# Turning y, and most of z, by DMA as integer codes, in a two-block transformer kernel

### What is the reference?

```python
# block 1: language adapter, LayerNorm, quantized FFN 256 -> 1024 -> 256
h = relu(x @ W1[lang] + b1[lang]) @ W2[lang] + b2[lang]
z = layernorm(x + h) * gamma[lang] + beta[lang]
g = gelu(q8(z) @ tern(w1a) + b1a)
x = x + q8(g) @ tern(w2a) + b2a
# block 2: subject's linear layer, quantized FFN with a depthwise convolution of 3 taps over the tokens
y = x @ Wsubj[subject].T + bsubj[subject]
a = q8(y) @ tern(w1b)
c = tap0 * a[t-1] + tap1 * a[t] + tap2 * a[t+1] + convb
x = x + q8(silu(c)) @ tern(w2b)
```

### What was edited?

z from the third batch on and y of every batch are written as 16-bit codes (value + 128, read as a float16 of units 2^-24) and turned by a DMA transpose; the split scales that carry the bias go in the same transpose as z. The offset of the codes is taken back by a bias row and a column sum computed once (`low_row`, `bias_units`, `low_columns`, `low_copy`). The middle tap of the last hidden block is no longer summed on GpSimd in any batch but added by a second transposing matmul into PSUM. Of the four down tiles of block 2 ScalarE now scales all (the last batch apart), and GpSimd adds and the store writes pairs. Every engine's order of steps is a new one; the loads of the second block's weights, of the table and of the first four raw weights stand at other places.

```diff
+        zq = [sb(f"zq{k}", [P, 2 * KD + 2, P], U16) for k in range(2)]
+        zqT = [sb(f"zqT{k}", [P, 2 * KD + 2, P], U16) for k in range(2)]
+        Z0 = 2
-        ry = sb("ry", [P, TB, D])
-        yT = [sb(f"yT{k}", [P, KD, S], BF16) for k in range(2)]
+        ry = sb("ry", [P, TB, D], U16)
+        ryT = [sb(f"ryT{k}", [P, TB, KD, P], U16) for k in range(2)]
+        def turned(b):
+            return KH - 2 if b == B - 1 else KH - 1
...
+            def transpose_z(b, p):
+                sp.wait_ge(s_rz, pair(b, p))
+                sp.wait_ge(s_qc, pair(b, p))
+                if b > Z0:
+                    sp.wait_ge(s_up, tile(b - 1, 2 * p + 1))
+                sp.dma_start_transpose(zqT[p][:, :, :], zq[p][:, :, :].rearrange("p n c -> p (n c)")).then_inc(s_zqT[p], 16)
+            def transpose_y(b):
+                sp.wait_ge(p_ry[0], b + 1)
+                sp.wait_ge(p_ry[1], b + 1)
+                wait(sp, p_up, KH * (b - 1))
+                sp.dma_start_transpose(ryT[b % 2][:, :, :, :].rearrange("p k j c -> p (k j) c"),
+                                       ry[:, :, :].rearrange("p k d -> p (k d)")).then_inc(p_yT, 16)
...
-            def lead_q(b):
-                act.wait_ge(p_yT, b + 1)
-                wait(act, p_up, KH * (b - 1))
-                act.activation(yT[b % 2][:, :, :], bank16(bank_y(b, 0), F16).rearrange("p (k s) -> p k s", k=KD),
-                               ACT.Copy, bias=-OFFSET).then_inc(p_yTe, 1)
...
-                pool.tensor_tensor(c[:, 2 * q:2 * q + 2, :], c[:, 2 * q:2 * q + 2, :],
-                                   mid[q % 2][:, :, :], ALU.add).then_inc(p_sum, 1)
+                pool.tensor_tensor(c[:, 2 * q:2 * q + n, :], c[:, 2 * q:2 * q + n, :],
+                                   mid[q % 2][:, 0:n, :], ALU.add).then_inc(p_sum, 1)
...
-            def add2(b, k):
-                pool.wait_ge(p_part, 2 * b + k // 2 + 1)
-                pool.tensor_tensor(tokens(b)[:, k, :], tokens(b)[:, k, :], down[:, k // 2, :], ALU.add).then_inc(p_o[k], 1)
+            def add2(b, p):
+                pool.wait_ge(p_part[p], 2 * b + 2)
+                n = PAIR * b + p
+                pool.tensor_tensor(xs[:, n, :, :], xs[:, n, :, :], down2_out[:, 2 * p:2 * p + 2, :], ALU.add) \
+                    .then_inc(p_o[p], 1)
...
-                dve.tensor_tensor(apad[:, f, 1:S + 1], bank(BANK_U[(KH * b + f) % 3]), dqb[b % 2][:, :], ALU.mult) \
-                    .then_inc(p_a, 1)
+                dve.scalar_tensor_tensor(out=apad[:, f, 1:S + 1], in0=bank(BANK_U[(KH * b + f) % 3]),
+                                         scalar=low_up[:, f:f + 1], in1=dqb[b % 2][:, :],
+                                         op0=ALU.add, op1=ALU.mult).then_inc(p_a, 1)
...
-            def transpose_y(b):
-                pe.wait_ge(p_ry[0], b + 1)
-                pe.wait_ge(p_ry[1], b + 1)
-                r16 = ry[:, :, :].bitcast(F16)
-                for k in range(TB):
-                    for j in range(KD):
-                        c = (j * TB + k) * P
-                        ins = pe.transpose(bank16(bank_y(b, 0), F16)[:, c:c + P],
-                                           r16[:, k, 2 * j * P:2 * (j + 1) * P:2], id16[:, :])
-                ins.then_inc(p_yT, 1)
...
                 for k in range(KD):
                     ins = pe.matmul(bank(BANK_U[g % 3]), w_up1[:, k, f * P:(f + 1) * P],
-                                    yT[b % 2][:, k, :], start=(k == 0), stop=(k == KD - 1))
+                                    ryT[b % 2][:, :, k, :].bitcast(F16), start=(k == 0), stop=(k == KD - 1))
```

More of the change, by code:

```diff
@@ L211, in build_program @@
         s_qT = sem("s_qT")
+        s_zqT = sems("s_zqT", PAIR)
+        s_pick = sem("s_pick")
+        s_low0 = sem("s_low0")
+        s_bias9u = sem("s_bias9u")
         s_xb = sem("s_xb")
@@ L242, in build_program, with middle @@
         dqy = sb("dqy", [P, TB])
-        ry = sb("ry", [P, TB, D])
-        yT = [sb(f"yT{k}", [P, KD, S], BF16) for k in range(2)]
+        ry = sb("ry", [P, TB, D], U16)
+        ryT = [sb(f"ryT{k}", [P, TB, KD, P], U16) for k in range(2)]
+        low_up = sb("low_up", [P, KH])
+        mid_last = [sb(f"mid_last{k}", [P, S]) for k in range(2)]
+        def turned(b):
+            return KH - 2 if b == B - 1 else KH - 1
+        def middle(b, f):
+            return mid[f // 2 % 2][:, f % 2, :] if f < KH - 1 else mid_last[b % 2][:, :]
         apad = sb("apad", [P, KH, SP2])
@@ L250, in build_program @@
         am2 = [sb(f"am2_{k}", [P, 1]) for k in range(TB)]
-        s2 = [sb(f"s2_{k}", [P, 1]) for k in range(TB)]
+        s2 = [sb(f"s2_{k}", [P, 2]) for k in range(PAIR)]
         qs2 = [sb(f"qs2_{k}", [P, 1]) for k in range(TB)]
@@ L268, in build_program @@
         BANK_W = {(2, 0): 0, (2, 1): 7, (3, 0): 2, (3, 1): 5}
-        dq2 = [sb(f"dq2_{k}", [P, 1]) for k in range(TB)]
+        dq2 = [sb(f"dq2_{k}", [P, 2]) for k in range(PAIR)]
+        down2_out = sb("down2_out", [P, TB, D])
         mid = [mid_all[k][:, 1:2 * S + 1].rearrange("p (r s) -> p r s", r=2) for k in range(2)]
@@ L430, in slot2, with store2, store_last @@
+            def store2(b, p):
+                sp.wait_ge(p_o[p], b + 1)
+                sp.dma_start(x_out[b][:, 2 * p:2 * p + 2, :], tokens(b)[:, 2 * p:2 * p + 2, :]).then_inc(p_st[p], 16)
+            def store_last(b, k):
+                sp.wait_ge(p_part[k // 2], 2 * b + k % 2 + 1)
+                sp.dma_start(x_out[b][:, k, :], tokens(b)[:, k, :]).then_inc(p_st[k // 2], 16)
             def slot2(s):
-                on(store2, s - 4, 3)
-                on(store2, s - 3, 0)
-                once(s, B - 5, transpose2, 2, 2)
+                on(store2, s - 2, 1)
@@ L444, in slot2 @@
                 on(transpose2, s, 0)
-                on(store2, s - 3, 2)
                 on(transpose2, s, 1)
+                once(s, B - 4, transpose2, 4, 2)
+                once(s, B - 3, transpose2, 5, 2)
+                once(s, B - 4, transpose2, 4, 3)
+                once(s, B - 2, transpose2, 6, 2)
+                once(s, B - 5, store2, 2, 0)
+                once(s, B - 4, store2, 3, 0)
+                once(s, B - 3, store2, 4, 0)
+                once(s, B - 2, store2, 5, 0)
+                once(s, B - 1, store2, 6, 0)
@@ L448, in load_ids @@
+                once(s, B - 2, transpose2, 6, 3)
+                once(s, B - 3, transpose2, 5, 3)
             def load_ids():
@@ L575, in round_z @@
                 act.wait_ge(s_qsz, pair(b, p))
-                wait(act, s_zT, pair(b, p - 1))
+                if b < Z0:
+                    wait(act, s_zT, pair(b, p - 1))
+                else:
+                    wait(act, s_zqT[p], 16 * (b - Z0))
                 for k in range(2):
-                    ins = act.activation(rz[:, k, :], z[p][:, k, :], ACT.Copy, scale=qsz[p][:, k:k + 1], bias=ROUND)
+                    o = rz[:, k, :] if b < Z0 else zq[p][:, KD * k:KD * (k + 1), :].rearrange("p n c -> p (n c)")
+                    ins = act.activation(o, z[p][:, k, :], ACT.Copy, scale=qsz[p][:, k:k + 1],
+                                         bias=ROUND if b < Z0 else CODE)
                 ins.then_inc(s_rz, 1)
@@ L680, in dequant2 @@
                 act.wait_ge(p_dn[k], b + 1)
[L681 to L686, removed]
+                act.wait_ge(p_dq2, pair(b, k // 2))
+                wait(act, p_o[k // 2], b)
+                act.activation(down2_out[:, k, :], bank(BANK_D2)[:, (k % 2) * D:(k % 2 + 1) * D], ACT.Copy,
+                               scale=dq2[k // 2][:, k % 2:k % 2 + 1]).then_inc(p_part[k // 2], 1)
             def slot2(s):
-                on(last_tap, s - 1, 2)
-                on(last_tap, s - 1, 3)
-                on(silu, s - 2, 0)
+                on(round2, s - 3, 3)
                 on(last_tap, s - 1, 4)
-                on(round2, s - 3, 3)
-                on(last_tap, s - 1, 5)
                 on(silu, s - 2, 1)
-                on(dequant2, s - 3, 1)
                 on(round_y, s, 0)
                 on(round_y, s, 1)
+                on(dequant2, s - 3, 1)
+                on(last_tap, s - 1, 5)
+                on(round2, s - 2, 0)
+                on(dequant2, s - 3, 2)
                 on(last_tap, s - 1, 6)
-                on(round2, s - 2, 0)
+                on(silu, s - 2, 2)
                 on(lead_scales, s)
+                on(dequant2, s - 3, 3)
                 on(last_tap, s - 1, 7)
-                on(silu, s - 2, 2)
-                on(lead_q, s)
                 on(lead, s + 1, 0)
@@ L762, in _, with scale_rows @@
             pool.memset(qc[:, :, :, :], 0.0)
+            def scale_rows():
+                for k in range(2):
+                    ins = pool.memset(zq_scales(k), 0.0)
+                ins.then_inc(s_pick, 1)
+                pool.wait_ge(s_pick, 1)
+                for k in range(2):
+                    pool.memset(zq_scales(k)[:, :, 0:1, 0:1], 1.0)
+                pool.memset(pick0[:, :], 0.0).then_inc(s_pick, 1)
```

(115 more changed lines are left out.)

477 lines of the change are left out of this document (234 added, 243 removed).

### What does the profiler show before the change?

One profiled execution on the slowest core, in us unless ns is written; L12 is line 12 of the kernel. 1 busy time (PEld: TensorE's weight loads), 2 busy tenths in 40 slices (PEclk: granted clock), 3 DMA queues, 4 the chain that ended last, 5 costly groups with the idle time before them and its releaser, 6 DMA issues.

```text
span 305.5 us, 6721 instructions
## 1 busy us (share of the span) xinstructions
PE 270.8 (89%) x1835; PEld 198.0 (65%) x1862; DVE 256.2 (84%) x627; ACT 246.9 (81%) x414; POOL 262.5 (86%) x387
## 2 busy tenths in 40 slices
PE   8497979989998999999988998999989899876895
PEld 7285646566575666767556676767777677645794
DVE  0259698999898899677899999999999999989772
ACT  1478699989899889578669969979799897968751
POOL 2187788889899799999998989999999999999661
PEclk9758699999999999999999999999999999979999
DMA  6796658465677343371123123432274253342875
GB/s 172 261 343 190 246 138 191 108 148 147 153 188 140 76 97 70 89 156 36 34 69 72 36 56 91 64 70 73 36 175 114 53 91 91 83 103 68 141 191 173
DMA packets 87048, 36.93 MB, mean 121 GB/s; under 512 B 71334, under 2 KB 84442, under 8 KB 87011
## 3 DMA queue, kind: packets, MB, share of 16 engines
q1 hardware_dynamic: 80560, 28.40, 39.8%
q10 hardware_dynamic: 6450, 8.10, 8.2%
HBM read 16.04 MB, written 4.19 MB: 66 GB/s over the span
## 4 chain that ended last, share of the span: by engine, by line
PE 51%; ACT 17%; issue 14%; DVE 8%; POOL 6%; DMA 3%; SPq 1%; ACTq 1%; DVEq 0%; POOLq 0%
PE banks L1405 8%; PE banks L1492 7%; PE banks L1347 5%; PE banks L1466 5%; PE banks L1441 5%; PE banks L1366 5%; ACT ry L621 3%; ACT g L658 3%; PE banks L1348 3%; DMA raw_all<-in_w1a 2%; PE banks L1383 2%; DVE apad L1117 2%; POOL r L834 2%; PE banks L1314 1%; ACT g L594 1%
## 5 line engine op out<-in xcount | busy, mean ns | idle before, releaser
L897 POOL TENSOR_TENSOR raw_all<-raw_all,mid 128x1024 f32<-128x1024 f32 x31 | 61.7, 1999 | 0.0
L647 ACT ACTIVATE banks<-apad,taps 128x512 f32<-128x512 f32 x64 | 44.2, 703 | 15.3 <-DVE apad L1117 15.3
L888 POOL TENSOR_SCALAR mid<-apad,taps,convb 128x512 f32<-128x512 f32 x64 | 48.8, 769 | 0.0
L1124 DVE SCALAR_TENSOR_TENSOR raw_all<-apad,taps,banks 128x512 f32<-128x512 f32 x64 | 46.1, 740 | 1.2 <-ACT banks L647 1.1
L1068 DVE TENSOR_REDUCE am<-g 128x1 f32<-128x1024 f32 x32 | 38.8, 1214 | 9.1 <-ACT g L594 8.8
L1117 DVE TENSOR_TENSOR apad<-banks,dqb 128x512 f32<-128x512 f32 x64 | 43.1, 686 | 3.1 <-PE banks L1441 2.6
L594 ACT ACTIVATE g<-banks,dqz 128x1024 f32<-128x1024 f32 x32 | 35.6, 1118 | 9.5 <-PE banks L1348 7.3
L1347 PE MATMUL banks<-tern,qT 128*128 128x512 bf16 x116 | 36.2, 386 | 3.4 <-ACT qcT L586 2.3
L1466 PE MATMUL banks<-id,raw_all 128*128 128x128 f32 x256 | 35.0, 279 | 4.3 <-ACT g L658 4.3
L834 POOL TENSOR_SCALAR r<-g,qs 128x1024 uint16<-128x1024 f32 x32 | 35.8, 1118 | 3.0 <-DVE qs L1080 2.6
L1130 DVE TENSOR_REDUCE am<-g 128x1 f32<-128x1024 f32 x30 | 36.3, 1210 | 2.0 <-ACT g L658 2.0
(11 more groups left out here) (141 smaller groups left out, 605.0 us busy)
## 6 DMA issues: line engine op xcount, KB each, us to landing
out_y<-xs SPq DMA_DIRECT2D x32, 128.0 KB, 2.0
xs<-in_x ACTq DMA_DIRECT2D x7, 512.0 KB, 4.5
x2T<-in_xT ACTq DMA_DIRECT2D x4, 512.0 KB, 5.8
wl<-in_cwl SPq DMA_DIRECT2D x8, 256.0 KB, 2.8
xT<-in_xT ACTq DMA_DIRECT2D x3, 512.0 KB, 3.6
cw<-in_cw SPq DMA_DIRECT2D x16, 64.0 KB, 3.5
raw_all<-in_w1a SPq DMA_DIRECT2D x1, 1024.0 KB, 7.0
raw_all<-in_w2a SPq DMA_DIRECT2D x1, 1024.0 KB, 9.0
```

Source lines behind the costliest of these rows:

```text
L647: act.activation(bank(BANK_U[g % 3]), apad[:, f, 2:S + 2], ACT.Copy, scale=taps[:, f, 2:3]).then_inc(p_last, 1)
L888: pool.tensor_scalar(mid[f // 2 % 2][:, f % 2, :], apad[:, f, 1:S + 1], taps[:, f, 1:2], convb[:, f:f + 1], ALU.mult, ALU.add).then_inc(p_ ...
L897: pool.tensor_tensor(c[:, 2 * q:2 * q + 2, :], c[:, 2 * q:2 * q + 2, :], mid[q % 2][:, :, :], ALU.add).then_inc(p_sum, 1)
L1124: dve.scalar_tensor_tensor(out=conv[b % 2][:, f, :], in0=apad[:, f, 0:S], scalar=taps[:, f, 0:1], in1=bank(BANK_U[(KH * b + f) % 3]), op0= ...
```

### How fast was the old version?

| | us |
|---|---|
| median of 3 runs (lowest, highest) | 305.92 (305.63, 306.86) |
| the profiled execution, its own time | 307.27 |
| its span | 305.5 |
| busy in the span: PE / DVE / ACT / POOL | 270.8 / 256.2 / 246.9 / 262.5 |
| one batch of block 2: the same step of the chain of waits (ACT g L658) starts at 203.55, 222.06, 240.60, 259.11 | 18.5 |
| DMA transposes of hidden tiles: 62, from issue to landing, median | 2.8 |

### What was expected?

The prediction took GpSimd to bound the second half and no engine to be full in the first. It summed 3 + 4 - 1.5 = 5.5 us off 305.9, predicting 300.5 us, range 293.5 to 306.5.

### What happened to the run time?

New time over old: 0.9598, so faster.

The kernel after takes 293.82 us (median of 4 runs, 293.64 to 294.72) beside 306.35 us for the kernel before in the same comparison: a ratio of 0.9598, with a 95% interval of 0.9568 to 0.9629. The profiled executions took 307.27 and 293.92 us, with spans of 305.5 and 292.0 us.

What follows compares the result with a forecast made beforehand.

Steps and rivals of the forecast that it cites:

- GpSimd bounds block 2, so its saving sets the gain: Second half of the kernel: GpSimd, busy 20.00 of 20 us, is the limit, so its 0.45 us a batch sets the gain.
- 0.45 us less a batch, 3 us in all: Second half: GpSimd sheds 1.0 and 0.5 us a batch, regains 1.1 us in output adds; about 3 us over seven batches.
- A third of ScalarE's 11.7 us in block 1, 4 us: First half: ScalarE drops 12 evictions of z pairs, 11.7 us; no engine is full, so a good third, 4 us, counts.
- The set-up work and the start: Start: new offset rows and columns, rescaled bias, and small loads ahead of the first weights; about 1.5 us lost.
- The way to the other side: One in-order DMA queue: z and y each 0.6 us late lose 12 us, giving 312 us; slower by over 0.5%: 0.14.
- All engines get slightly lighter: Second half: TensorE, ScalarE and VectorE trade work and, like GpSimd, get slightly lighter, leaving GpSimd's 0.45 us to set the gain.

### Why was the prediction wrong in size?

The forecast was faster, 300.5 us; 293.82 us was measured, a gain of 12.5 us where 5.5 were expected. The main cause of the outcome, as far as the runs show it: z and y turned by DMA take work and waits off TensorE and ScalarE, the last middle tap moved to TensorE takes 0.9 us a batch off GpSimd, and a new order of steps has z and y ready early enough that the DMA's time is hidden. Neither the means nor the order did it alone. With all parts of the change put into the old order the kernel took 328.51 us beside 303.37 for the kernel before; with the new order but z, y and the tap done by the old means, 335.15 beside 305.34; with both, 293.82 beside 306.35.

By stages of the two profiles, the forecast's terms stand beside what was measured as follows (`up` is the first matmul of block 2's hidden layer).

| | forecast, us gained | measured, us gained |
|---|---|---|
| start and set-up, measured to the first gelu | -1.5 | 3.5 |
| block 1, first gelu to first `up` | 4 | 4.0 |
| block 2, first `up` to the end | 3 | 6.0 |

Of the 8.0 us between the two sums, 3.0 lie in block 2, where the step that failed is shown, and 5.0 ahead of it, where the cause stays open. Some of the set-up work lies behind the first gelu, so the first two rows part only roughly; together they are 2.5 us booked and 7.5 measured.

- **"GpSimd bounds block 2, so its saving sets the gain" failed.** It was read from 20.00 busy us of 20. GpSimd was full because it worked off a backlog, at 17.5 us a batch, while the others took 18.5 us. With the last middle tap alone moved to TensorE, 0.9 us a batch off GpSimd, the kernel was no faster (307.64 us beside 303.37) and GpSimd waited in each of the last three batches. The sign stood in the profile of before: the steps in its chain of waits came every 18.5 us, longer than the 17.5 us in which the full engine repeated its own.
- **"0.45 us less a batch, 3 us in all" was too small for that reason.** GpSimd's own period fell only from 17.5 to 17.23 us, 0.27 us, but the batch fell from 18.5 to 17.23, 1.3 us, as the pace passed from the other engines to GpSimd. What held the others at 18.5 us in the old order is not shown: with y alone turned by DMA there, the kernel took 307.69 us beside 303.37, and a batch still 18.5 and 18.8 us. In the new order two limits lie close together. Putting y alone back on TensorE gave 18.9 us a batch and 301.17 us beside 305.34 for the kernel before; putting the tap alone back on GpSimd gave 18.4 us and 302.26. From the first `up` to the end the kernel after takes 158.8 us, with y back 165.2, with the tap back 166.9, the kernel before 164.8: both had to fall. The 6.0 us gained there are less than seven times 1.3, as the steady pace holds for about four batches.
- **"A third of ScalarE's 11.7 us in block 1, 4 us" came out in size; that it did so for its reason is not shown.** From the first gelu to the first `up` the profile gained 4.0 us, and ScalarE fell from 19.51 to 15.36 busy us of 20. But the relief alone brought nothing: with z alone turned by DMA in the old order the kernel took 315.56 us beside 303.37. With z alone put back on TensorE in the new order, its steps placed late, it took 317.75 us beside 306.13, and TensorE's matmuls waited 13.4 us for ScalarE's evictions; in the kernel before that wait was 2.3 us. So the new order depends on the DMA far more than the old one suffered from the evictions, and how many of the 4.0 us are z's and how many the order's can't be split by these runs.
- **The set-up work and the start, booked as 1.5 us of loss, had the wrong sign.** The first gelu starts at 32.4 us instead of 35.9, though the first weights land 1.7 us later (14.6 for 12.9 us). But kernels with the old start had it anywhere from 32.7 to 36.0 us, and TensorE's clock differs there: before it is at half up to about 22 us and again from 29.2 to 35.2 us, just ahead of the first gelu, after only once, up to about 28.6 us. So these 3.5 us are not shown to be the new order's, and the cause stays open.
- **The way to the other side, one queue that brings z and y late, was real.** It is what the old order does with z: with z alone by DMA there, TensorE's matmuls stood idle 8.3 us in three waits for z to land, the gelu 12.8 us for TensorE, and the kernel took 315.56 us beside 303.37. In the kernel after the same matmuls wait 0.3 us, once. The size in the forecast, 312 us, was near for z alone and too small for all parts in the old order, 328.51 us, where 11.5 us more are lost in block 2.
- **"All engines get slightly lighter" held**: TensorE 270.8 to 265.6 us busy, ScalarE 246.9 to 236.2, VectorE 256.2 to 255.2, GpSimd 262.5 to 260.2. With all parts of the change in the old order ScalarE and GpSimd were as light (236.8 and 261.1), and the kernel was 8% slower.

What stays open: the steps put into an order that wasn't made for them stand where the trace showed their inputs ready, and another place may be better; the late placement of z, with two buffers, took the ratio from 1.072 to 1.042. So the runs show that none of these halves reached the gain, not how good each could be made. With the new order and all old means 31.7 us of the distance to the kernel after lie ahead of block 2, where z is turned, and 8.9 us in it. The down tiles by pairs were never run alone, and the order of block 2 was not taken apart further.

The Trainium skill, "PSUM — Partial Sum Buffer", section "Engine vs sequencer instructions", says that the queues of ScalarE, VectorE and GpSimd are strict FIFO and that matmuls start and complete in program order. The runs here agree: in the old order TensorE's wait for z held up the work behind it, 8.3 us of its matmuls in all.

The Trainium skill, "VectorE: DVE Perf Modes", section "Rules for kernel authors", advises TensorE for a 128x128 transpose where PSUM will do and DMA otherwise. In this kernel the measurement goes the other way: by DMA y lands after 3.3 us, against about 1.7 us of TensorE and eviction, and the kernel is still 2.8% faster for it than the same kernel with y turned on TensorE (2.5% by the times), with 5.4 us between the issue and the first use. It does so only beside the rest of the change: in the old order y by DMA gained nothing (307.69 us beside 303.37).

### What carries over to other kernels?

An engine at 100% in a stretch is the limit only if the batch takes as long as that engine's own steps; compare its period with that of the chain before pricing its work, since a backlog looks the same. When work moves from an engine to a DMA, price two things apart: what the engines are relieved of, and how far ahead of its use the input is ready in the static order; in the old order the relief can turn into a loss larger than itself (z by DMA alone: ScalarE 8.9 us lighter, the kernel 12.2 us slower). When a change has a part that moves work and a part that moves steps, their effects don't add: here +8% and +10% alone, as the steps were placed, and -4% together. And an engine's clock can differ between two profiles in a stretch, so look at it before a stretch is put down to the change.

### What did the runs show of the hardware that was not expected?

A DMA transpose of a pair of z tiles with their scales (128 x 768 of 16 bits) lands in 2.6 us in the median and one of a whole batch of y (128 x 1024) in 3.3 us, with 20 more of them than the 62 of before in the same queue; mean DMA traffic rose from 121 to 142 GB/s and the queue's share from 39.8% to 50.1%, and TensorE's matmuls waited 0.3 us in all for z.

The durations of GpSimd's instructions add up to more than the time: the steps of a batch sum to about 17.6 us in the kernel after, with a period of 17.23. So a sum of means overstates that engine's period by some 2%.
